# Offset stage of a four-layer image kernel: int8 codes on VectorE, a third set of output buffers, and six constant loads moved into the sampling loop

### Which function is being tuned?

```python
def _L1_conv_ref(x, W_ref, b_ref, W_ws, b_ws):
    BS, C, H, W, K = (4, 16, 96, 96, 3)
    KE = K * K
    M = (KE - 1) // 2
    P = K // 2
    B, Cc, Hh, Ww = x.shape
    off = jax.lax.conv_general_dilated(x, W_ref, (1, 1), ((P, P), (P, P)), dimension_numbers=('NCHW', 'OIHW', 'NCHW')) + b_ref[None, :, None, None]
    off = off.transpose(0, 2, 3, 1).reshape(B, Hh, Ww, Cc, M, 2)
    center = K // 2
    sym = 2.0 * center - off
    zeros = jnp.zeros((B, Hh, Ww, Cc, 1, 2), x.dtype)
    offs = jnp.concatenate([off, zeros, sym], axis=-2)
    gh = jnp.linspace(0.0, 1.0, Hh)
    gw = jnp.linspace(0.0, 1.0, Ww)
    base = jnp.stack(jnp.broadcast_arrays(gh[:, None], gw[None, :]), axis=-1)
    coords = offs + base[None, :, :, None, None, :]
    samp = _grid_sample_zeros(x, coords[..., 0], coords[..., 1])
    scr = samp.transpose(3, 4, 0, 1, 2).reshape(B, Hh, Ww, Cc, KE)
    out = jnp.einsum('bhwck,ck->bhwc', scr, W_ws) + b_ws
    return out.transpose(0, 3, 1, 2) + x
```

### Which lines change?

The codes (a limit to -100 and 100 with conversion to int8, 1024 elements a partition) are computed by VectorE instead of GpSimd, ahead of part3 in VectorE's order. The output buffers have 3 slots instead of 2; `at` and `rounded` have one buffer instead of two. Six constants of the last stage are loaded by SyncE at pair 4 of the sampling loop instead of at group 2 of the offset stage.

```diff
-        SLOTS, IN_SLOTS = 2, 2
+        SLOTS, IN_SLOTS = 3, 2
...
-        across_dist, pick_dist, at, rounded, apart, rest = ([sb(f"{n}{s}", [FULL, COLS]) for s in range(2)] for n in (
-            "across_dist", "pick_dist", "at", "rounded", "apart", "rest"))
+        across_dist, pick_dist, apart, rest = ([sb(f"{n}{s}", [FULL, COLS]) for s in range(2)] for n in (
+            "across_dist", "pick_dist", "apart", "rest"))
+        at, rounded = sb("at", [FULL, COLS]), sb("rounded", [FULL, COLS])
...
-                since(act, even_done, n - 1)
-                act.activation(rounded[n % 2][:], at[n % 2][:], ACT.Identity, bias=whole[:, 0:1], scale=0.5
+                since(act, even_done, n)
+                act.activation(rounded[:], at[:], ACT.Identity, bias=whole[:, 0:1], scale=0.5
...
+                since(dve, apart_done, n)
...
+            def code(n):
+                dve.wait_ge(odd_done, n + 1)
+                dve.tensor_scalar(codes[slot(n)][:, :, cols(n)], out[slot(n)][:, PICKS_AT:SIGN_AT, cols(n)], -BEYOND, BEYOND,
+                                  ALU.max, ALU.min).then_inc(codes_done, 1)
...
                 if n >= 2:
+                    code(n - 2)
                     part3(n - 2)
...
-            def code(n):
-                pool.wait_ge(odd_done, n + 1)
-                pool.tensor_scalar(codes[slot(n)][:, :, cols(n)], out[slot(n)][:, PICKS_AT:SIGN_AT, cols(n)], -BEYOND, BEYOND,
-                                   ALU.max, ALU.min).then_inc(codes_done, 1)
-
-            for n in range(TOTAL + 2):
-                if 1 <= n <= TOTAL:
+            for n in range(TOTAL + 1):
+                if n:
                     part2(n - 1)
-                if n > 1:
-                    code(n - 2)
...
-            (self.gather[:], ins["gather_rows"]), (self.column[:], ins["pick_column"]), (self.kind[:], ins["kind_column"]),
+            (self.gather[:], ins["gather_rows"]), (self.column[:], ins["pick_column"]), (self.kind[:], ins["kind_column"])]
+
+    def late_loads(self, ins):
+        return [
             (self.w_all[:], ins["W_ws"].partition_broadcast(128)),
             (self.ident[:], ins["identity"]), (self.b_col[:], ins["b_ws"]), (self.conv_band[:], ins["conv_band"]),
             (self.conv_halo[:], ins["conv_halo"]), (self.conv_bias[:], ins["conv_bias"])]
...
+        LATE_PAIR = 4
...
+                if q == LATE_PAIR:
+                    load(ready.late_loads(ins), late_loaded)
...
                     since(sp, y_done, coming - 1)
+                    sp.wait_ge(late_loaded, len(ready.late_loads(ins)) * 16)
                     samples_written(IN_C)
```

More of the change, by code:

```diff
@@ L1375, in even @@
                 dve.wait_ge(rounded_done, n + 1)
-                dve.tensor_scalar(out[slot(n)][:, PICKS_AT, cols(n)], rounded[n % 2][:], -WHOLE, None, ALU.add
+                dve.tensor_scalar(out[slot(n)][:, PICKS_AT, cols(n)], rounded[:], -WHOLE, None, ALU.add
                                   ).then_inc(even_done, 1)
@@ L1382, in place @@
                     dve.wait_ge(first_dist_done, g + 1)
+                since(dve, apart_done, n)
                 per = ROWS_OF_UNIT
                 lines = base[:, u * per:(u + 1) * per].unsqueeze(2).broadcast_to([FULL, per, SIDE])
-                dve.scalar_tensor_tensor(at[s][:].rearrange("p (g w) -> p g w", w=SIDE),
+                dve.scalar_tensor_tensor(at[:].rearrange("p (g w) -> p g w", w=SIDE),
                                          pick_dist[s][:].rearrange("p (g w) -> p g w", w=SIDE), -0.5 * SIDE, lines,
@@ L1393, in beside @@
                 since(dve, share_done, n - 1)
-                dve.scalar_tensor_tensor(apart[s][:], out[slot(n)][:, PICKS_AT, cols(n)], -2.0, at[s][:], ALU.mult, ALU.add
+                dve.scalar_tensor_tensor(apart[s][:], out[slot(n)][:, PICKS_AT, cols(n)], -2.0, at[:], ALU.mult, ALU.add
                                          ).then_inc(apart_done, 1)
@@ L1610, with sample_and_weigh @@
 PICK_SCALE = -1.0 / ONE
-def sample_and_weigh(nc, own, own_images, at, samples, ready):
+def sample_and_weigh(nc, own, own_images, at, samples, ready, ins):
     with ExitStack() as ctx:
@@ L1688, in sample_and_weigh @@
         x_loaded = [sem(f"x_loaded{s}") for s in range(2)]
+        late_loaded = sem("late_loaded")
+        LATE_PAIR = 4
         terms_done, sums_done, y_done = sem("terms_done"), sem("sums_done"), sem("y_done")
@@ L2351, in program @@
                       ready, ins)
-        sample_and_weigh(nc, own, own_images, at, samples, ready)
+        sample_and_weigh(nc, own, own_images, at, samples, ready, ins)
         finish_images(nc, own, samples, ready, out, out_stored)
```

### Where does the old version spend its time?

How to read it: one execution, slowest core, us unless ns; L and a number is a source line. 1 busy time by engine, 2 the same in 40 slices (tenths; PEclk the granted TensorE clock), 3 DMA queues, 4 the chain that set the end, 5 groups by cost and what they waited for, 6 DMA issues and landing times. The chain is left out here.

```text
span 2965.1 us, 40791 instructions; the slowest of 8 cores (2950.6 to 2965.1 us)
## 1 busy us (share of the span) xinstructions
PE 2549.1 (86%) x15312; PEld 1182.2 (40%) x15312; DVE 1608.6 (54%) x2565; ACT 953.5 (32%) x1864; POOL 882.3 (30%) x857
## 2 busy tenths in 40 slices
PE   3699999996997999678764436999999999999989
PEld 2588888884784444233321101222222222222222
DVE  7356555664550100354545245777777777777752
ACT  6322222222121332000002124555555555555520
POOL 3211111110200000000005345555555555565541
PEclk9999999997998999898987767999999999999999
DMA  3011111111636999798856752323333333333321
GB/s 115 27 36 36 36 36 36 36 65 58 207 123 167 289 286 286 238 271 263 263 167 166 144 137 83 94 84 94 87 93 84 100 103 93 101 103 101 93 74 48
DMA packets 197162, 365.05 MB, mean 123 GB/s; under 512 B 42324, under 2 KB 133992, under 8 KB 190056
## 3 DMA queue, kind: packets, MB, share of 16 engines
q1 hardware_dynamic: 148488, 194.22, 23.4%
q10 hardware_dynamic: 41312, 145.97, 16.8%
q0 software_dynamic: 7168, 22.26, 2.3%
HBM read 304.48 MB, written 53.69 MB: 121 GB/s over the span
## 5 line engine op out<-in xcount | busy, mean ns | idle before, releaser
L1975 DVE SCALAR_TENSOR_TENSOR smp_picked<-ready_picks,ready_column,smp_line 128x512 f32<-128x512 int8 x1024 | 705.5, 744 | 220.9 <-PE smp_line L1863 220.9
L1924 ACT ACTIVATE smp_away<-smp_t 128x512 int32<-128x512 f32 x1024 | 556.2, 595 | 432.4 <-PE smp_t L1824 432.4
L2043 POOL TENSOR_SCALAR smp_near<-smp_away 128x1024 f32<-128x1024 int32 (+1 forms) x544 | 548.6, 1009 | 451.8 <-ACT smp_away L1924 418.6
L1863 PE MATMUL smp_line<-smp_near,smp_columns 64*64 64x512 f32 x4096 | 557.7, 615 | 6.8 <-DVE smp_picked L1975 5.9
L294 PE MATMUL att_proj<-feats_coarse,att_w_coarse 128*128 128x512 f32 x768 | 305.8, 398 | 17.9 <-POOL att_w_fine L480 17.9
L296 PE MATMUL att_proj<-feats_fine,att_w_coarse 128*128 128x512 f32 x768 | 299.9, 391 | 0.0
L295 PE MATMUL att_proj<-feats_coarse,att_w_fine 128*128 128x512 f32 x768 | 299.4, 390 | 0.0
L1873 PE MATMUL smp_value_ps<-smp_picked,ready_fold 128*32 128x512 f32 x2048 | 272.7, 605 | 1.0 <-DVE smp_picked L1975 1.0
L1824 PE MATMUL smp_t<-ready_coords,ready_spread 64*128 64x512 bf16 x1024 | 200.9, 389 | 62.1 <-PEq L37 60.1
L1824 PEld LDWEIGHTS smp_t<-ready_coords,ready_spread 64*128 64x128 bf16 x1024 | 49.1, 92 | 482.2 <-ACT smp_away L1924 357.4
L881 PE MATMUL win_v_ps<-win_slots,win_x_t 128*128 128x512 f32 x512 | 228.0, 599 | 3.3 <-ACT win_x_t L921 3.1
(11 more groups left out here) (219 smaller groups left out, 2827.0 us busy)
## 6 DMA issues: line engine op xcount, KB each, us to landing
win_slots<-in_Wv_w_dram SPq DMA_DIRECT2D x64, 1024.0 KB
ready_picks<-codes ACTq DMA_DIRECT2D x248, 256.0 KB, 3.7
exp_w<-in_Wout_w_dram ACTq DMA_DIRECT2D x16, 2048.0 KB
window_w<-in_Wout_w_dram ACTq DMA_DIRECT2D x14, 2048.0 KB
attended<-exp_y SPq DMA_DIRECT2D x16, 528.0 KB, 15.1
off_x_in<-attended SPq DMA_DIRECT2D x8, 1056.0 KB
ln_x<-in_tokens_dram SPq DMA_DIRECT2D x16, 512.0 KB
w_ring<-in_Wqk_p_dram SPq DMA_DIRECT2D x16, 512.0 KB
```

Source lines behind the costliest of these rows:

```text
L1863: last = pe.matmul(lines[i][half * SIDE:(half + 1) * SIDE, :], columns[slot][d, :], by[d, half, :], start=True, stop=True)
L1924: act.activation(to[:, half, :], t[:], ACT.Abs, scale=ONE).then_inc(away_done, 1)
L1975: dve.scalar_tensor_tensor(picked[(PAIR * tile + i) % (2 * GROUP)][:].rearrange("p (r x) -> p r x", r=PHASES), picks[m // LOADED][:, i, m ...
L2043: pool.tensor_scalar(to, by, -1.0 / ONE, 1.0, ALU.mult, ALU.add).then_inc(near_done, 1)
```

### How long did it take before?

| what | value |
|---|---|
| median of 3 runs | 2980.41 us (2978.24 to 2990.12) |
| profiled execution | 2966.83 us, span of its slowest core 2965.1 us |
| offset stage, first matmul to first matmul of sampling | 1564.3 to 1803.0 us |
| DVE, POOL, ACT busy between 1563 and 1803 us | 87.62, 109.51, 47.64 us |
| DMA engines in that stretch | mean share 0.65, 145 GB/s (1803 to 2870 us, sampling: 0.33, 91 GB/s) |
| constant loads issued by SyncE | 1596.5 to 1617.4 us, of which the six that move: 1614.3 to 1617.4 us |

### What was predicted before the run?

Not compute: with a third slot, SyncE and the DMA engines set the offset stage's pace. Group 7 sooner 62 us, plus tail 5, minus denser transfers 10, gives 57 us less: 2923 us, between 2905 and 2947 us.

### Did it help?

The kernel now needs 1.4% less time.

The changed kernel took 2942.44 us (median) against 2981.63 us for the kernel before in the same comparison: ratio 0.9862, 95% interval 0.9836 to 0.9889, 39 us less. The forecast was 2923 us, between 2905 and 2947 us, 57 us less.

What follows compares the result with a forecast made beforehand.

Steps and rivals of the forecast that it cites:

- The direction: Whole kernel: faster by over 0.5% with chance 0.95, within 0.5% 0.04, slower 0.01.
- ScalarE's waits: Offset stage: a third output slot removes nearly all of the 110.4 us that ScalarE waits for stores.
- the tail: Last group's start to sampling, 37.2 us: may lose some 5 us, as the codes move to VectorE.
- The chain of loads: SyncE's input loads in the offset stage: group 7 starts near 1704 us against 1765.8, 62 us sooner.
- the discount of 10 us for denser transfers: Offset stage: some 10 us of gain given back, as DMA engines already carry about 155 of 240 us.
- Constants: Six loads leaving the offset stage: 3.1 us of issue, some 5 us of transfer; group 3's load lands near 1624, not 1631 us.
- The strongest way to the other side: Offset stage: int8 conversion equally slow on VectorE, 59.2 us in all, DMA engines full; kernel 2985 us; no separate chance.

### Why the prediction's time was right and its reasons only in part

The time, 2942.44 us, lies inside the forecast range, 19 us above the point. That it does is in part luck: the step below put the gain down to the wrong part of the change. By the forecast's working the codes' move was worth only 5 us, so the same kernel with the codes left on GpSimd should have kept all but 5 us of the gain; it lost 18 to 20.5 us of it in the stage. The direction and the stage were right: the offset stage shrank from 238.1 to 187.0 us (mean of the cores; 189.4 us in a second execution), and sampling and last stage kept their length (1162.4 and 1162.8 us).

**The main cause of the gain is the codes' move from GpSimd to VectorE, not the third slot.** Put into the kernel before as its only change, it shortened the stage by 32.3 us, to 205.8 us. With the late constants and the single buffers of `at` and `rounded` added (the change with two slots) the stage took 199.6 us; the third slot brought the last 10 to 13 us. A third slot alone was not run; from the other variants it is an estimated 22 to 24 us. The parts overlap: with slot and late constants but the codes on GpSimd the stage took 207.5 us. Taking each part out of the changed kernel gives the same order: without the codes' move 20.5 us are lost, without the third slot 12.6 us, without the late constants 9.1 us (2.4 us less each against the change's second execution; that difference is the error, so the last two are hardly told apart).

**ScalarE's waits.** The forecast said that nearly all of the 110.4 us that ScalarE waited for stores would go because of the third slot. This step failed. The waits did go, but half of them hung on the codes: with codes on VectorE and still two slots ScalarE waited 55.7 us. The forecast read the 110.4 us as stores that had yet to land, and on the slowest core of the kernel before only 43.3 us were that; 43.6 us passed before ScalarE could issue the stores, and 23.5 us went into issuing them. ScalarE issues a group's store from its own program, behind both units of the group after it, and the store waits for the codes. On GpSimd these took 3.7 us a unit, with GpSimd's other work between them, and the store was issued 16.7 us after the start of the group in whose pass it stands; on VectorE they took 1.07 us and it was issued after 10.5 us. A late store costs twice: it lands late for whoever waits for its slot, and it holds ScalarE meanwhile. The second cost stays with three slots: with the codes back on GpSimd, groups 3 and 4 lay 20.3 us apart instead of 15.6. I had priced the codes by the tail alone (the stretch from the last group's start to the first matmul of sampling), 5 us; they were worth 32.

**The chain of loads.** The forecast followed SyncE's queue: group 3's load behind the constants, group 6's behind the slow stores of the core's own rows. That order is right, but its times were too early: groups 4 and 5 followed 15.6 and 18.5 us apart, where 13 us each were forecast, and the own rows' stores were put at 84 us after the stage's first matmul, and came at 101.8 us (114.4 us before). They stand behind the store of group 3's shares, and the last of those shares is made only in the pass of the next group, 23 us after group 3 starts. From the first of these stores to group 6's matmuls it took 39.7 us, where 36 us were kept from before. So group 7 started 37.4 us sooner, and not 62 us. The tail shrank by 7.1 us, where 5 were forecast. 37.4 + 7.1 = 44.5 us on the slowest cores, against a forecast of 57 us after the discount of 10 us for denser transfers: the chain of loads was 24.6 us too optimistic, and the discount made up for part of it.

**What bounds the stage now** is the DMA engines' work together with SyncE's order; how much each of them counts is not shown. Share times length gave 155 us before and after (0.65 of 238.7 us, 0.80 of 194.2 us). With the own rows' stores moved behind the last load, group 7 started 27.6 us sooner, but the stage was only 4 to 6 us shorter (183.2 us). For 40 of its last 50 us the DMA engines' share was then 0.99 to 1.22; and SyncE, which issues in program order, issued the last store 25.5 us after its data was ready, against 5.8 us in the changed kernel. The Trainium skill, page "DMA: Bandwidth & Descriptors", section "Issuing engines are not separate DMA queues", says that transfers issued from different engines share the same 16 DMA engines and interleave. By this rule the moved stores still compete with the stores of SyncE and ScalarE behind them, and the trace agrees as far as the share of 1.20 and 1.22 goes, in the 20 us in which both engines issue stores.

**Constants.** 7 us were forecast for the six of them; back in the offset stage they cost 7 to 9 us, and the sampling loop did not notice them (1162.8 us from its first matmul to the end with them, 1162.7 us without).

**The strongest way to the other side**, a conversion as slow on VectorE as on GpSimd, did not come: 1070 ns for 1024 elements, just under the 1.1 to 1.5 us forecast.

### What carries over to other kernels?

When an engine both computes and issues stores, read the time from a group's start to the issue of its stores, and see which instruction released them: a slow operation on a side engine that is idle half of the time (GpSimd was busy for 109.5 us of 240) can set the pace through that issue. A wait that the profile puts down to a store's landing is to be split at the issue of that store: here 43.6 of 110.4 us came before it. Before adding a buffer against a wait, ask whether the wait is for a free buffer or for a late issue; here moving the slow operation, and with it the late issue, brought 32 us by itself, and the third buffer 10 to 13 us on top. A gain forecast from a wait that vanishes is then to be checked against the DMA engines' share in that stage, which rose from 0.65 to 0.80 here, and against the program order of the engine that issues the loads.

### What did the runs show of the hardware that was not expected?

- GpSimd's times for one-input operations lie far apart. The limit to int8 from bf16, 1024 elements, took 3703 ns, and a copy of 512 elements from f32 to bf16 1745 ns, but the sampling loop's scale and add, 1024 elements from int32 to f32, 1046 ns in the same trace. VectorE did the int8 one in 1070 ns. The Trainium skill, page "GPSIMD Engine Reference", section "Engine selection", calls one-input work on GpSimd roughly line-rate. The 1046 ns agree, set beside VectorE's 1070 ns for as many elements; the 3703 ns do not, and the measurement decides. Which of the operand types or of the operations makes it slow was not tried.
- VectorE's own operations were longer while GpSimd computed the codes: `off_at` 1064 ns before, 728 ns with the codes alone moved, 970 ns in the change with the codes back on GpSimd, 691 ns in the change; part3 903, 679, 901 and 678 ns. So the 17.1 us of codes raised VectorE's busy time in the stage only from 86.3 to 89.8 us. The Trainium skill, page "SBUF — State Buffer", section "Who interferes with whom", says that a VectorE instruction with two SBUF inputs contends with a GpSimd instruction that reads SBUF. Both operations have two SBUF inputs, and the traces agree for them; `off_rest`, with two as well, kept its 680 and 678 ns, and no run here separates why.
- Windows with the same full DMA share moved very different numbers of bytes: 142 GB/s at 1.17 between 1700 and 1720 us of the changed kernel, just behind the issue of the own rows' stores, and 276 GB/s at 1.16 in one window of the kernel with these stores moved. Which stores are the slow ones was not tried.
- Issuing a transfer can itself take long: SyncE's issue of an input load took 0.6 us at group 7 of the kernel before and 11.7 us at group 6, behind the own rows' stores, with the DMA engines' share at 1.18 between 1690 and 1700 us. Everything behind it in SyncE's program waits with it.
